# Moving sums of reloaded expert outputs and a bias addition between TensorE, VectorE and GpSimd

### What does this kernel compute?

```python
x = x + _L0_xattn_ref(_layernorm(x), ctx_1024, ...)   # 16 heads, 32 context rows
x = x + _L0_ffn_ref(_layernorm(x), ...)               # 8 experts, each takes its best 256 tokens
x = x + _L1_xattn_ref(_layernorm(x), ctx_1024, ...)   # 8 heads
x = x + _L1_ffn_ref(_layernorm(x), ...)               # 8 groups of 256 tokens: (x W1 + b1) W2 + b2
```

### What does the change do?

Batch 2 alone is summed on TensorE, batch 3 on GpSimd. VectorE adds the first buffer for two batches instead of four. The last dense tiles come ahead of the bias rows on TensorE. The last three products `w21` are made before the second attention, in another bank, and eight clock-keeping products stand where they were. The second of the three remaining sums waits behind the transposes of batch 0. For the last batch GpSimd adds the bias to `x_in` early, and VectorE adds the attention's projection to that at the end; GpSimd's `final(1)` now waits for the first of VectorE's last products.

```diff
# TensorE, inside the second attention
+KEEP_RAMP = 8
-            if L.a == 1 and u == use_q(L, 2):
-                pe.wait_ge(w21_ready, ROUTED + 2)
...
-            if L.a == 1 and i == 0:
-                pe.wait_ge(back_copied, 2)
...
             pe_transpose_tokens(pe, n, 0, TX)
+            if behind_rows is not None:
+                behind_rows()
...
-                    if first_scores is not None:
-                        first_scores()
+                    if L.a == 1:
+                        keep_clock(KEEP_RAMP, TX)
                     pe_transpose_tokens(pe, n, 2, TX)
# ScalarE
             else:
+                behind_rows()
                 rounded_q(0)
                 copy_back(2)
                 normalise()
-                copy_back(3)
                 tokens(1)
# GpSimd
+            last = slice(TPB * (B - 1), TILES)
+            pool.wait_ge(dense_added, 2 * TILES)
+            pool.wait_ge(y_whole, 16)
+            chain.step(P_.tensor_tensor(x_in[:, last, :], x_in[:, last, :], y_back[0][:, last, :], ALU.add))
+            pool.wait_ge(x2_ready, 2)
+            pool.wait_ge(y_half[1], 32)
+            chain.settle()
+            chain.step(P_.tensor_tensor(x_in[:, last, :], x_in[:, last, :], y_back[1][:, last, :], ALU.add))
+            pool.wait_ge(y_loaded[B - 1], 16)
+            chain.settle()
+            P_.tensor_tensor(x_in[:, last, :], x_in[:, last, :], y_last(B - 1), ALU.add).then_inc(x_last, 1)
             for b in range(2, B):
                 pool_normalise(pool, chain, x_in, 2, b)
...
             def final(b):
                 span = slice(TPB * b, TPB * (b + 1))
                 pool.wait_ge(fin_copied, b + 1)
-                pool.wait_ge(x3c_ready, b + 1)
+                pool.wait_ge(x3c_ready, b + 2)
...
             chain.settle()
+            add_bias(B - 1, x_in)
             for b in range(2):
                 pool_normalise(pool, chain, x_mid, 3, b)
...
             final(0)
-            pool.wait_ge(xn_dve[3], TPB)
-            add_bias(B - 1)
+            pool.wait_ge(fin_ready, 1)
             final(1)
# VectorE
-            V.tensor_tensor(x_in[:, :, :], x_in[:, :, :], y_back[0], ALU.add).then_inc(x_first, 1)
-            dve.wait_ge(x_first, 1)
+            chain.step(V.tensor_tensor(x_in[:, 0:2 * TPB, :], x_in[:, 0:2 * TPB, :], y_back[0][:, 0:2 * TPB, :], ALU.add))
+            chain.settle()
...
-                    dve.wait_ge(back_copied, b - 1)
+                    if b == 2:
+                        dve.wait_ge(back_copied, 1)
+                    else:
+                        dve.wait_ge(x_last, 1)
...
             for b in (B - 2, B - 1):
-                dve.wait_ge(x3c_ready, b + 1)
+                if b == B - 1:
+                    dve.wait_ge(x3c_ready, 1)
+                    span = slice(TPB * b, TPB * (b + 1))
+                    chain.step(V.tensor_tensor(x_add[:, span, :].rearrange("p j d -> p (j d)"), sum_bank[:, :],
+                                               x_add[:, span, :].rearrange("p j d -> p (j d)"), ALU.add))
+                    chain.settle()
+                else:
+                    dve.wait_ge(x3c_ready, b + 2)
# TensorE, ahead of the second attention
-            for b in range(1, B - 1):
+            for b in range(1, B):
                 dense_down_batch(1, b)
             for half in range(2):
                 bias_rows(half)
-            dense_down_batch(1, B - 1)
+            third = slice(2 * TPB, 3 * TPB)
+            pe.wait_ge(expert_ready, HALVES * SPARSE)
+            pe.wait_ge(dense_added, TILES + 3 * TPB)
+            back_sum(x_in[:, third, :], first=True)
+            pe.wait_ge(y_whole, 16)
+            back_sum(y_back[0][:, third, :])
+            pe.wait_ge(dense_added, 2 * TILES)
             for half in range(2):
                 bias_everywhere(half)
...
-            keep_clock(KEEP_BACK[0], ctx_bank)
-            pe.wait_ge(x_first, 1)
-            for b in range(2, B):
-                back_sum(b, x_in, first=True)
-            keep_clock(KEEP_BACK[1], TX)
-            pe.wait_ge(y_half[1], 32)
-            for b in range(2, B):
-                back_sum(b, y_back[1])
+            for g in range(SEARCHED, GEMMS):
+                combined(g)
+
+            def second_sum():
+                pe.wait_ge(y_half[1], 32)
+                back_sum(y_back[1][:, third, :])
...
             def ramp():
-                last_sums()
+                pe.wait_ge(y_loaded[2], 16)
+                back_sum(y_last(2), last=True)
                 pe.wait_ge(c21_copied, 2)
+                pe.wait_ge(w21_ready, ROUTED + 2)
```

More of the change, by code:

```diff
@@ L37 @@
 KEEP_VALUES = 7
+KEEP_RAMP = 8
 KEEP_ROUTER = 2
-KEEP_BACK = 4, 4
 Y_BUFFERS = 3
@@ L110, in build @@
         fin_bank = ring[2], ctx_bank, score_bank[0], ring[0]
-        back_bank = sum_bank, ctx_bank
         dense_ring = bank[0], bank[1], bank[6], bank[7]
@@ L254, in build @@
         log_ready, rough_ready = sem("log_ready"), sem("rough_ready")
-        x_first, back_psum, back_copied = sem("x_first"), sem("back_psum"), sem("back_copied")
+        back_psum, back_copied, x_last = sem("back_psum"), sem("back_copied"), sem("x_last")
         root_ready, xn_act = sem("root_ready"), sem("xn_act")
@@ L643, in keep_clock, with pe_attention @@
                 nc.tensor.matmul(dst[:, :], ksm("ones"), ksm("neg0"), start=True, stop=True)
-        def pe_attention(pe, L, n, aside, ramp=None, first_scores=None):
+        def pe_attention(pe, L, n, aside, ramp=None, behind_rows=None):
             def keys_ready(b):
@@ L731, in act_tokens, with act_attention @@
                                  ACT.Copy).then_inc(xn_t_ready[n], 1)
-        def act_attention(act, L, n, first_scores=None):
+        def act_attention(act, L, n, behind_rows=None):
             def tokens(b):
@@ L742, in copy_back @@
                 act.wait_ge(back_psum, b - 1)
-                nc.scalar.activation(x_in[:, TPB * b:TPB * (b + 1), :].rearrange("p j d -> p (j d)"), back_bank[b - 2][:, :],
+                nc.scalar.activation(x_in[:, TPB * b:TPB * (b + 1), :].rearrange("p j d -> p (j d)"), sum_bank[:, :],
                                      ACT.Copy).then_inc(back_copied, 1)
@@ L1026, in _, with add_bias @@
                 add(e)
+            last = slice(TPB * (B - 1), TILES)
[9 more added lines that the diff above has]
+            P_.tensor_tensor(x_in[:, last, :], x_in[:, last, :], y_last(B - 1), ALU.add).then_inc(x_last, 1)
             for b in range(2, B):
                 pool_normalise(pool, chain, x_in, 2, b)
-            def add_bias(b):
+            def add_bias(b, x):
                 P_.tensor_tensor(x_add[:, TPB * b:TPB * (b + 1), :].rearrange("p (g t) d -> p g t d", t=TPG),
-                                 x_mid[:, TPB * b:TPB * (b + 1), :].rearrange("p (g t) d -> p g t d", t=TPG),
+                                 x[:, TPB * b:TPB * (b + 1), :].rearrange("p (g t) d -> p g t d", t=TPG),
                                  c21[:, 2 * b:2 * b + 2, :][:, :, None, :].to_broadcast([P, 2, TPG, D]),
@@ L1048, in _ @@
             chain.settle()
+            add_bias(B - 1, x_in)
             for b in range(2):
                 pool_normalise(pool, chain, x_mid, 3, b)
-                add_bias(b)
+                add_bias(b, x_mid)
             pool.wait_ge(moments_ready[3], B - 1)
@@ L1054, in _ @@
             pool_centre(x_mid, slice(TPB * (B - 2), TPB * (B - 1))).then_inc(xn_pool[3], 1)
-            add_bias(B - 2)
+            add_bias(B - 2, x_mid)
             final(0)
-            pool.wait_ge(xn_dve[3], TPB)
-            add_bias(B - 1)
+            pool.wait_ge(fin_ready, 1)
             final(1)
@@ L1156, in last_combined @@
                 nc.scalar.activation(w21[:, SEARCHED:GEMMS, :].rearrange("p g d -> p (g d)"),
-                                     ring[0][:, 0:(GEMMS - SEARCHED) * D], ACT.Copy).then_inc(w21_ready, 1)
+                                     score_bank[1][:, 0:(GEMMS - SEARCHED) * D], ACT.Copy).then_inc(w21_ready, 1)
             act_attention(act, att[1], 2, last_combined)
@@ L1418, in combined_product @@
                 else:
-                    dst = ring[0][:, (g - SEARCHED) * D:(g - SEARCHED + 1) * D]
+                    dst = score_bank[1][:, (g - SEARCHED) * D:(g - SEARCHED + 1) * D]
                 product = nc.tensor.matmul(dst, w1[:, g, k, :], w2t[:, g, k, :], start=(k == 0), stop=(k == OT - 1),
@@ L1620, in _, with back_sum @@
                 bias_rows(half)
-            dense_down_batch(1, B - 1)
+            def back_sum(rows, first=False, last=False):
+                product = nc.tensor.matmul(sum_bank[:, :], k32("ident"), rows.rearrange("p j d -> p (j d)"),
+                                           start=first, stop=last, skip_group_check=True)
+                if last:
+                    product.then_inc(back_psum, 1)
+            third = slice(2 * TPB, 3 * TPB)
+            pe.wait_ge(expert_ready, HALVES * SPARSE)
@@ L1629, in _ @@
```

(12 more changed lines are left out.)

### What did one profiled run look like?

The page is one execution under the profiler, slowest core; times in us unless marked ns, Lnnn a source line. Parts: engine busy times, 40 slices in busy tenths (PEclk is TensorE's granted clock), DMA queues, the critical chain, the costliest instruction groups (busy, mean ns, idle before and its releaser), DMA issues.

```text
span 204.3 us, 3800 instructions
## 1 busy us (share of the span) xinstructions
PE 181.5 (89%) x1441; PEld 127.7 (63%) x1441; DVE 132.6 (65%) x394; ACT 76.5 (37%) x166; POOL 86.6 (42%) x127
## 2 busy tenths in 40 slices
PE   4798889999998998899999999998788988979970
PEld 4674235566487965566889999994343836355860
DVE  0788787969356487776962311336877696964794
ACT  2221635363613355342203355224028525345340
POOL 4074689160606600000077777870000682456570
PEclk9999999999999999999999999999999999999999
DMA  5999999941010310000012211577600000000014
GB/s 130 397 405 429 410 419 343 308 138 51 6 51 0 106 13 2 3 0 0 3 41 58 55 52 39 55 226 183 235 2 0 0 3 0 0 0 5 0 51 154
DMA packets 17441, 22.34 MB, mean 109 GB/s; under 512 B 3696, under 2 KB 13424, under 8 KB 16912
## 3 DMA queue, kind: packets, MB, share of 16 engines
q1 hardware_dynamic: 15408, 19.68, 27.3%
q0 software_dynamic: 1440, 1.62, 4.3%
q10 hardware_dynamic: 576, 0.81, 1.2%
HBM read 16.01 MB, written 6.09 MB: 108 GB/s over the span
## 4 chain that ended last, share of the span: by engine, by line
PE 58%; DVE 22%; DMA 8%; POOL 4%; issue 3%; ACT 1%; SPq 1%; DVEq 0%; ACTq 0%
PE bank L1452 5%; PE bank L534 5%; PE bank L574 4%; PE bank L636 4%; PE bank L1594 4%; PE bank L1584 4%; DVE m_max L827 4%; PE bank L1511 3%; PE bank L627 3%; DMA ctx_rows<-in_ctx 3%; PE bank L591 3%; DMA probs<-y 3%; PE bank L504 3%; PE bank L1420 3%; PE bank L620 2%
## 5 line engine op out<-in xcount | busy, mean ns | idle before, releaser
L926 POOL TENSOR_SCALAR ln_v<-moments 128x4 f32<-128x4 f32 x10 | 1.9, 195 | 59.8 <-DVE moments L888 59.7
L1002 POOL DMA_INDIRECT probs<-dispatch_rows,slot_token x12 | 11.6, 965 | 34.2 <-DVE slot_token L1303 30.8
L827 DVE TENSOR_REDUCE m_max<-bank 128x16 f32<-128x512 f32 x24 | 15.4, 685 | 9.1 <-PE bank L550 9.1
L534 PE MATMUL bank<-xn_t,w_att 128*128 128x512 f32 x32 | 16.7, 636 | 1.8 <-ACT xn_t L730 1.5
L1016 POOL DMA_INDIRECT y<-xn_t,slot_token x12 | 15.3, 1272 | 4.2 <-issue 2.4
L778 ACT ACTIVATE probs<-bank 128x512 f32<-128x512 f32 x24 | 13.0, 593 | 5.6 <-PE bank L581 5.6
L730 ACT ACTIVATE xn_t<-bank 128x512 f32<-128x512 f32 x16 | 9.5, 594 | 14.4 <-PE bank L504 14.4
L574 PE MATMUL bank<-q_t,k_bd 32*128 32x512 f32 (+1 forms) x48 | 13.8, 640 | 0.0
L1439 PE MATMUL bank<-xn_t,w_up 128*128 128x512 f32 x24 | 13.2, 631 | 0.0
L1452 PE MATMUL bank<-w_down,x_add 128*128 128x128 f32 x64 | 12.7, 280 | 0.0
L1452 PE MATMUL bank<-w_down,mid_one 128*128 128x128 f32 x64 | 12.4, 275 | 0.0
(11 more groups left out here) (175 smaller groups left out, 442.9 us busy)
## 6 DMA issues: line engine op xcount, KB each, us to landing
y<-zero SPq DMA_DIRECT2D x3, 1024.0 KB, 26.2
w2t<-in_w2t SPq DMA_DIRECT2D x1, 2048.0 KB, 12.9
w<-in_w SPq DMA_DIRECT2D x1, 2048.0 KB, 17.4
w_down<-in_w_down SPq DMA_DIRECT2D x1, 1536.0 KB, 23.9
x_in<-in_x SPq DMA_DIRECT2D x4, 256.0 KB, 6.8
dispatch_rows<-xn SPq DMA_DIRECT2D x4, 256.0 KB, 2.4
xn<-y SPq DMA_DIRECT2D x1, 1024.0 KB
probs<-y SPq DMA_DIRECT2D x4, 256.0 KB, 4.0
```

Source lines behind the costliest of these rows:

```text
L534: return nc.tensor.matmul(dst[:, :], w_att[L.a][:, (W_Q, W_QS)[i], :], rhs, start=True, stop=True)
L827: nc.vector.tensor_reduce(m_max[:, i * per:(i + 1) * per, 0:L.heads], ring[u % 3][:, :].rearrange("p (j h k) -> p j h k", j=per, h=L.heads ...
L1002: P_.indirect_dma_start(rows[:, e * HALVES + h, :], None, dispatch, bass.IndirectOffsetOnAxis(ap=slot_token[:, c:c + 1].bitcast(U32), axis ...
```

### What were the times without the change?

| what | number |
|---|---|
| time, median of 3 runs | 205.25 us (204.53 to 206.37) |
| profiled execution: time, span | 206.08 us, 204.3 us |
| TensorE busy, VectorE busy, GpSimd busy | 89%, 65%, 42% of the span |
| granted TensorE clock, mean | 0.998 |
| last scatter-add (DMA): start, duration | 135.42 us, 4.78 us |
| reload of buffer 2, batch 0: issued; median landing of its kind | 140.28 us, 3.5 us later |
| VectorE, `x_in` + first buffer, all four batches | 140.68 us, 2.29 us long |
| VectorE, `x_in` + last buffer, batch 0 (L1357) | 144.27 us, 0.69 us long |
| first four clock-keeping products (L643) | 1.03 us |
| ScalarE, copy of batch 3's sum (L743) | 156.35 us, 0.58 us long |
| GpSimd, batch 2 normalised (L949) | 160.94 us, 1.45 us long |
| VectorE, query addition of batch 1, and the next one (L818) | 0.69 us, 1.61 us |

### What was expected?

TensorE was taken to bound most stages, but the change acts at two joints where it waits. Gains of 1.0, 0.2 and 1.35 us, together given as 2.5, take 205.25 to 202.75; predicted 202.7 us, between 201.4 and 204.2.

### Did it help?

The kernel now needs 1.0% less time.

The changed kernel took 203.32 us in the median of 12 runs (201.99 to 205.95), the kernel before 205.39 us in the 12 runs beside them (204.10 to 206.71). The ratio is 0.990, 95% interval 0.987 to 0.993: 2.05 us faster (1.4 to 2.7).

A forecast was written before the change was run, and what follows sets the result against it.

The forecast's parts named there:

- The end: Last batch: two 8-column VectorE operations beside GpSimd's additions shrink by 2.0 us together, VectorE adds one 0.69 us operation; gain 1.35 us.
- In front of the second attention: Joint behind the scatter-adds: the query projection starts near 149.3 instead of 150.33 us, 1.0 us gained.
- an earlier start of VectorE: Batch 0's last add starts at the reload's landing, estimated 143.8, instead of VectorE's own 144.27 us: 0.5 us.
- transposes that no longer stand behind four sums: Batch 0's transposes, held behind four sums until 149.21 us, go first: 0.6 us more, less little for the remaining sum.
- The products taken out of the attention: Second attention: removing 2.68 us of chain products gives almost nothing beyond the copy's 0.2; GpSimd's batch 2 was ready only at 162.39.
- one copy less on ScalarE: One copy of 0.58 us less on ScalarE gives 0.2 us.
- The feared other side: GpSimd's new additions and earlier bias addition slow three or four query-making VectorE operations by 0.9 us each, giving 205.8 us.

### Why was the prediction right, and which of its terms were not?

The forecast was 202.7 us, 2.5 us under the kernel before; 203.32 us was measured, ratio 0.990 (0.987 to 0.993), 2.05 us faster. By the traces two causes carry it: about 1.3 us at the end, where GpSimd's additions no longer hold up two short VectorE operations, and about 1.0 us in front of the second attention, where its query projection begins earlier. 0.37 us more lies between them, and about 0.25 us is given back at the last store.

**The end: right in mechanism and size.** The forecast said that two VectorE operations on 8 columns, 1.18 and 1.19 us long, were held up by GpSimd's additions beside them, and that 1.35 us would come back. With the end of the change alone, the kernel was 1.3 us faster (ratio 0.9935, 0.9908 to 0.9962); the two operations took 0.17 us each, and the stretch from the last residual sum (VectorE's addition of the attention's projection to the last batch) to VectorE's last product fell from 7.70 to 6.39 us, and was 6.39 or 6.40 us in all four traces with the new end and nothing added to it. With two additions that nothing uses put back beside them, 2.04 us together, the operations took 0.96 us each and the stretch 7.98 us. So GpSimd's additions as such hold them up. The Trainium skill says this in "SBUF — State Buffer", section "Who interferes with whom": a VectorE instruction with two SBUF inputs contends with a GpSimd instruction that reads SBUF, and the ports that they share are an exclusive lock. The trace agrees: with the additions put back, which ran from 194.97 to 197.01, the two operations took 195.07 to 196.03 and 196.06 to 197.02, each to the end of the addition beside it, while an addition of 512 columns that reads one input from PSUM kept 0.68 us beside GpSimd's final addition. What the forecast left out: with the final addition held back the last stores are issued closer together, the last one takes 2.6 us to land instead of 2.3, and the span ends 3.0 us behind the last product instead of 2.7.

**In front of the second attention: right in size, but one of three edits was enough, and a landing that nobody forecast has a part in it.** The forecast moved the first query product (TensorE's first matmul of the query projection) 1.0 us ahead. Counted from the issue of the last scatter-add it came 14.91 us behind in the kernel before and 14.38 with only the end changed; with the new order 13.54, and 13.34 to 13.96 in three variants that keep the new order and the moved products: 0.96 us between the means of two and of four traces. The forecast split this into an earlier start of VectorE (0.5 us: the halved first addition and the earlier dense tile) and transposes that no longer stand behind four sums (0.6 us).

- With the dense tile ahead of the bias rows as the only edit, the first query product came 13.56 us behind the scatter-add's issue, and VectorE waited 0.84 us for the reload although its first addition still took 2.29 us. So the earlier tile was enough: beside it, neither the halved addition nor the moved sums were needed. The halved addition without the earlier tile was not run.
- With the sum put ahead of the transposes again, the first query product stood 1.08 us behind the layer norm, as in the changed kernel (1.09); the reload that the sum waits for had landed by 10.25 us behind the scatter-add's issue. The 0.6 us of the forecast were there in the one execution they were read from: its reload let the sums begin only at 11.80 us, and from the layer norm to the query product it took 1.74 us. With only the end changed, and the sums still ahead, they began at 11.13 us and it took 1.08. So that term hangs on which execution was read, and that the total came out at 1.0 is in part luck: the measured 0.96 us is 0.63 from an earlier layer norm and 0.33 from behind it.
- What the forecast did not have: in all six kernels with the dense tile first the scatter-add landed 3.4 to 3.5 us behind its issue, against 4.8 and 4.2 in the two without. In those two the chain that ended last ran through that landing, the reload of the second buffer (5.59 and 5.54 us) and the sums, not through VectorE's additions; with the dense tile as the only edit the sums began at 10.56 us. So the query product came earlier on two paths, VectorE's and that of the reload. No run separates them, and why the landing is sooner is not shown.

**The products taken out of the attention: undersized.** The forecast gave the 2.68 us of products next to nothing beyond 0.2 us for one copy less on ScalarE. The copy gave 0.02 us at most: from the first query product to the transposes of batch 1 it was 5.95 us before and 5.93 after. From those transposes to the last residual sum it was 37.59 us before and 37.24 after; with the products put back, and the copy still gone, 37.60. So the products gave 0.35 us, and that the sum came out near the forecast's 0.2 us is luck. Only 0.10 us of this is TensorE's own wait. The rest appears behind it: ScalarE no longer copies the products out (0.49 us) ahead of batch 3's deviation, GpSimd begins to normalise batch 3 8.20 us behind the transposes of batch 1 instead of 8.61, and the VectorE operations that meet it are through sooner (1.01 and 1.61 us before; 0.85 and 1.45 after). The chain's 2.68 us was no measure of the gain, since GpSimd's batch 2 was ready only just before the products ended. The forecast also missed that the products fill a wait: with them back in the attention, and no clock-keeping products in the wait, TensorE idled for 4.57 us, the granted clock fell to the lower of its two levels for part of the time (means of 0.71 and 0.80 of full speed from 142 to 149 and from 149 to 156 us), and four query matmuls took 2.69 us instead of 1.97.

**The feared other side did not come.** GpSimd's additions of batch 3 were to slow the additions that make the queries. The one that makes batch 0's query took 0.69 us before and after. The only new meeting was off the chain: GpSimd's first addition of batch 3 took 2.30 us, its other two 1.27, beside VectorE's own of 1.22 us.

Terms of the trace: 0.96 + 0.37 + 1.31 - 0.25 = 2.4 us, inside the measured 1.4 to 2.7. How much the front part gives by itself in time stays open: without the end of the change the ratio was 0.9884 with an interval of 0.983 to 0.994, which is 1.2 to 3.5 us.

### What carries over to other kernels?

A short VectorE operation that takes six times as long as its neighbour and ends together with a GpSimd instruction is probably held up by it, as the two here were: move that instruction to a moment when VectorE reads one input from PSUM, even at the price of one more VectorE operation. Before a join of several engines, give first the work on which the longest chain behind it depends: moving one block of matmuls ahead of another did here what three edits were meant to do. The length of a group in the chain is not its price (2.68 us of products gave 0.35): look for what becomes ready just behind it. And read a wait from more than one execution before it becomes a term of a sum: one of 0.6 us here was absent from the next trace of the same order.

### What did the runs show that I had not expected?

The last scatter-add landed sooner with the new order, though nothing of it was changed. Transfers from the start of its issue, in the kernel before (135.42 to 140.25 us) and in the kernel with the dense tile alone (134.16 to 140 us); the columns are packets, MB and share of the 16 engines' time, then, by issue, the time to landing:

```profile
q0 software_dynamic: 432, 0.20, 38.1%
...
q8 instruction: 1, 0.02, 1.3%
...
y<-xn_t,slot_token POOLq DMA_INDIRECT x1, 4.8
```

```profile
q8 instruction: 1, 0.02, 1.0%
...
y<-xn_t,slot_token POOLq DMA_INDIRECT x1, 3.4
```

A packet of 0.02 MB that loads instructions falls in this time. In the two traces with the old order it ran 1.6 and 2.1 us behind the start of the issue, among the scatter-add's own packets, and the scatter-add landed after 4.8 and 4.2 us. In the six traces with the dense tile first it ran 4.7 to 5.1 us behind, and the landing took 3.4 to 3.5 us. The Trainium skill, "Runtime: NRT & Kernel Launch", section "Instruction fetch mechanics", says that an engine fetches its instructions by a DMA of its own in blocks of 16 KiB, at a cost mostly hidden. If the packet is the cause, it costs 0.7 to 1.4 us of landing time here. The two go together in all eight traces, but the packet was not moved by itself, so the cause is not shown. For VectorE most of it was lost again in the changed kernel: the reload that follows took 4.6 us, against 3.2 in the kernel before. With only the end changed that reload took 4.7 us and was issued later besides. TensorE's sums, which wait for the next reloads, could begin sooner.
